# Transposed scores through a ring of three PSUM banks, the value sums turned by transposes in that ring, and scores four tiles ahead

**Profile.** How to read it: one execution, slowest core, us unless ns; L and a number is a source line. 1 busy time by engine, 2 the same in 40 slices (tenths; PEclk the granted TensorE clock), 3 DMA queues, 4 the chain that set the end, 5 groups by cost and what they waited for, 6 DMA issues and landing times. The chain is left out here.

```text
span 1527.9 us, 37601 instructions
## 1 busy us (share of the span) xinstructions
PE 1314.8 (86%) x14323; PEld 888.9 (58%) x14323; DVE 895.5 (59%) x2433; ACT 796.4 (52%) x1572; POOL 729.3 (48%) x1348
## 2 busy tenths in 40 slices
PE   5999999979999998425699707999999999999957
PEld 2677777737777776422377502566556566566535
DVE  5666566546566664674133245777777777777652
ACT  3455555545555554300123144777777777777643
POOL 1656666506666664005345522555555555555500
PEclk9999999999999999656799956999999999999978
DMA  7610000054000000270135355877777666666300
GB/s 223 93 37 2 2 2 2 2 102 65 2 2 1 3 2 1 54 264 32 55 79 102 54 123 167 271 236 209 224 207 212 189 190 201 190 195 192 120 2 28
DMA packets 116476, 158.02 MB, mean 103 GB/s; under 512 B 15480, under 2 KB 102392, under 8 KB 114880
## 3 DMA queue, kind: packets, MB, share of 16 engines
q1 hardware_dynamic: 109512, 150.74, 35.0%
q0 software_dynamic: 6784, 4.87, 2.4%
HBM read 87.73 MB, written 67.83 MB: 102 GB/s over the span
## 5 line engine op out<-in xcount | busy, mean ns | idle before, releaser
L410 ACT ACTIVATE t_Pt<-t_psT 128x512 f32<-128x512 f32 x512 | 278.4, 595 | 232.0 <-PE t_psT L304 232.0
L352 DVE CUSTOM_DVE_ANT_0 t_Z<-t_psS,a0b_L 128x1024 f32<-128x1024 f32 x256 | 310.2, 1220 | 147.6 <-issue 144.4
L375 POOL TENSOR_SCALAR t_Z<-t_Z,t_m 128x1024 f32<-128x1024 f32 x256 | 287.2, 1122 | 0.0
L304 PE MATMUL t_psT<-idf,t_Z 128*128 128x128 f32 x2048 | 278.4, 280 | 8.4 <-POOL t_Z L375 7.6
L846 ACT ACTIVATE t_Pt<-t_psT 128x512 f32<-128x512 f32 x384 | 215.6, 597 | 132.4 <-PE t_psT L666 66.0
L304 PEld LDWEIGHTS t_psT<-idf,t_Z 128*128 128x128 f32 x2048 | 223.1, 143 | 97.9 <-issue 52.2
L740 DVE TENSOR_REDUCE t_mm<-t_psS 128x1 f32<-128x640 f32 (+1 forms) x256 | 219.0, 856 | 78.8 <-PE t_psS L639 55.8
L639 PE MATMUL t_psS<-a1b_KT,a1b_QT 72*128 72x512 bf16 (+3 forms) x672 | 206.4, 336 | 2.5 <-DVE t_mm L741 2.4
L263 PE MATMUL t_psS<-a0b_KT,a0b_QT 72*128 72x512 bf16 x512 | 154.6, 384 | 5.1 <-PEq L78 3.3
L821 POOL TENSOR_SCALAR t_Zb<-t_Zb,t_neg 128x384 f32<-128x384 f32 (+1 forms) x256 | 138.9, 559 | 6.6
L653 PE MATMUL t_psT<-idf,t_Zb 128*128 128x128 f32 x704 | 135.4, 283 | 0.3 <-ACT t_Pt L846 0.2
(11 more groups left out here) (349 smaller groups left out, 1717.7 us busy)
## 6 DMA issues: line engine op xcount, KB each, us to landing
t_A<-relative_rows SPq DMA_DIRECT2D x192, 192.0 KB, 3.0
relative_rows<-t_rows SPq DMA_DIRECT2D x172, 192.0 KB, 2.4
relative_rows<-hT SPq DMA_DIRECT2D x84, 192.0 KB
t_A<-relative_rows SPq DMA_DIRECT2D x64, 128.0 KB, 2.6
a1b_QT<-query_parts SPq DMA_DIRECT2D x24, 192.0 KB
x_B<-in_b SPq DMA_DIRECT2D x1, 4096.0 KB
x_A<-in_a SPq DMA_DIRECT2D x1, 4096.0 KB
a0b_QT<-query_parts SPq DMA_DIRECT2D x6, 576.0 KB
```

The source lines that it names most:

```text
L304: last = nc.tensor.transpose(psT[:, half, k * P:(k + 1) * P], Z[:, j, kt * P:(kt + 1) * P], idf[:])
L352: nc.vector.tensor_tensor_reduce(out=Z[:, j, :], in0=psS[:, j % 2, :], in1=L[:, qt, :], scale=1.0, scalar=3e38, op0=ALU.add, op1=ALU.min, ...
L375: nc.gpsimd.tensor_scalar(Z[:, j, :], Z[:, j, :], -1.0, m[:, j:j + 1], ALU.mult, ALU.add).then_inc(s_sub, 1)
L410: nc.scalar.activation(Pt[:, qt % 2, j, half * (N // 2):(half + 1) * (N // 2)], psT[:, half, :], ACT.Exp).then_inc(s_exp, 1)
```

**Timings so far.**

| | before |
|---|---|
| median of 3 runs | 1530.0 us (1525.42 to 1530.15) |
| span of the profiled execution | 1527.9 us |
| TensorE matmul busy | 1314.8 us, 86% |
| VectorE busy | 895.5 us, 59% |
| ScalarE busy | 796.4 us, 52% |
| GpSimd busy | 729.3 us, 48% |
| granted TensorE clock, mean | 0.927 |

**Task.**

```
pre = silu(x @ Wpre + bpre)                       # b n 128
logits = einsum('bnc,bmc->bnm', pre, pre) / sqrt(c)
q, k, v = (x @ W).reshape(b, n, 16, 8).transpose(0, 2, 1, 3)   # Wq, Wk, Wv
score = einsum('bhnd,bhmd->bhnm', q, k) / sqrt(8)
attn = softmax(pi[0] * logits[:, None] + score, axis=-1)       # 1024 x 1024, 16 heads, 2 batches
out = einsum('bhnm,bhmd->bhnd', attn, v) -> b n 128
return out @ Wproj + bproj + residual
```

**Change tried.**

- `psT` has three banks in place of two; `psF` is gone. Each half of a step takes the next bank of this ring, and so does each fold. Who takes a bank waits for what used it last: a half's exponential or a fold's division.
- The fold transposes each 128 x 128 block of `Os` against the identity, in place of the product with the 128 x 36 matrix `fold`.
- Scores run four steps ahead of the transposes (before: three). `psS` still holds two steps.
- VectorE's division comes after its step u + 4, where u is the step behind which TensorE folds (before: after step u + 2).
- The loops run over the steps of all groups of heads, without the special first and last group.

```diff
-    idf, fold = con["idf"], con["fold4"]
+    RR, AHEAD = 3, 4
+    FOLDS = QUADS * QT_N // GRP
+    idf = con["idf"]
+    fold_tile = lambda c: (c + 1) * GRP * J + J + 1
+    folds_before = lambda u: sum(1 for c in range(FOLDS - 1) if fold_tile(c) < u)
+    half_item = lambda u, half: 2 * u + half + folds_before(u)
+    fold_item = lambda c: 2 * (fold_tile(c) + 1) + c if c < FOLDS - 1 else 2 * QUADS * NTILE + c
...
-        psT = ph.pb("psT", [P, 2, N // 2])
+        psT = ph.pb("psT", [P, RR, N // 2])
         psO = ph.pb("psO", [P, GRP * P])
-        psF = ph.pb("psF", [P, GRP, P])
...
+                held = {}
+                def take(n, kind, count):
+                    was, before = held.get(n % RR, ("", 0))
+                    held[n % RR] = kind, count
+                    if was == "half":
+                        pe.wait_ge(s_exp, before)
+                    if was == "fold":
+                        pe.wait_ge(s_div, before)
+                    return psT[:, n % RR, :]
...
+                    hq, qt, j = v // NTILE, v % NTILE // J, v % J
+                    if v == NTILE:
+                        pe.wait_ge(s_rest, 16 * (SPLIT + SPLIT * SPLIT))
+                    if v >= 2:
...
                         pe.wait_ge(s_z, v - 1)
...
-                        last = nc.tensor.matmul(psS[:, j % 2, k0:k0 + 512], QT[0:KR, hq * J + j, qt * P:(qt + 1) * P],
+                        last = nc.tensor.matmul(psS[:, v % 2, k0:k0 + 512], QT[0:KR, hq * J + j, qt * P:(qt + 1) * P],
                                                 KT[0:KR, hq * J + j, k0:k0 + 512], start=True, stop=True)
                     last.then_inc(s_s, 1)
...
+                def turned(u):
+                    pe.wait_ge(s_sub, u + 1)
+                    for half in range(2):
+                        out = take(half_item(u, half), "half", 2 * u + half + 1)
+                        for k in range(4):
+                            kt = half * 4 + k
+                            last = nc.tensor.transpose(out[:, k * P:(k + 1) * P], Z[:, u % J, kt * P:(kt + 1) * P], idf[:])
+                        last.then_inc(s_t, 1)
+                def values(g):
...
                     pe.wait_ge(s_exp, (g + 1) * J * 2)
                     if qt == 0:
                         pe.wait_ge(s_vh, hq + 1)
-                    if qt == GRP or (qt == 0 and not first):
...
+                    if g and g % GRP == 0:
+                        pe.wait_ge(s_os, g // GRP)
...
-                def to_rows(hq, o, first=False):
...
-                    pe.wait_ge(s_os, hq * 2 + (o + 1))
-                    if not first:
-                        pe.wait_ge(s_div, hq * 2 + o)
+                def to_rows(c):
+                    out = take(fold_item(c), "fold", c + 1)
+                    pe.wait_ge(s_os, c + 1)
                     for t in range(GRP):
-                        last = nc.tensor.matmul(psF[:, t, 0:J * W], Os[:, t * P:(t + 1) * P], fold[:], start=True, stop=True)
+                        last = nc.tensor.transpose(out[:, t * P:(t + 1) * P], Os[:, t * P:(t + 1) * P], idf[:])
                     last.then_inc(s_f, 1)
...
-                def quad(hq, first=False, final=False):
...
-
-                        pe.wait_ge(s_sub, u + 1)
-                        for half in range(2):
-                            if not (first and i == 0):
-
-                                pe.wait_ge(s_exp, u * 2 + (half - 1))
-                            for k in range(4):
-                                kt = half * 4 + k
-                                last = nc.tensor.transpose(psT[:, half, k * P:(k + 1) * P], Z[:, j, kt * P:(kt + 1) * P], idf[:])
-                            last.then_inc(s_t, 1)
-                        if i + 3 < NTILE:
-                            scores(hq, i + 3, u + 3)
-                        elif not final:
...
-                        if j == 1 and qt:
-                            values(hq, qt - 1, first)
-                        elif j == 1 and not first:
-                            values(hq - 1, QT_N - 1, False)
-                        if qt == 5 and j == 1:
-                            to_rows(hq, 0, first)
-                        if qt == 1 and j == 1 and not first:
-                            to_rows(hq - 1, 1)
-
...
-                for i in range(3):
-                    scores(0, i, i)
-                quad(0, first=True)
...
-                values(QUADS - 1, QT_N - 1, False)
-                to_rows(QUADS - 1, 1)
+                for v in range(AHEAD):
+                    scores(v)
+                for u in range(QUADS * NTILE):
+                    turned(u)
+                    if u + AHEAD < QUADS * NTILE:
+                        scores(u + AHEAD)
+                    if u % J == 1 and u > J:
+                        values(u // J - 1)
+                    for c in range(FOLDS - 1):
+                        if u == fold_tile(c):
+                            to_rows(c)
+                values(QUADS * QT_N - 1)
+                to_rows(FOLDS - 1)
...
-                def divide(hq, o):
...
-                    dve.wait_ge(s_f, hq * 2 + (o + 1))
-                    rows = psF[:, :, 0:J * W].rearrange("p t (j d) -> p t j d", d=W)
+                def divide(c):
+                    dve.wait_ge(s_f, c + 1)
+                    hq, o = c // 2, c % 2
+                    rows = psT[:, fold_item(c) % RR, :].rearrange("p (t j d) -> p t j d", t=GRP, j=J)
                     nc.vector.reciprocal(rz[:], rows[:, :, :, DH]).then_inc(s_rz, 1)
-                    dve.wait_ge(s_rz, hq * 2 + (o + 1))
-                    out = attn[:, b * QT_N + o * GRP:b * QT_N + (o + 1) * GRP, bass.ts(hq, J * DH)]
+                    dve.wait_ge(s_rz, c + 1)
+                    out = attn[:, b * QT_N + o * GRP:b * QT_N + (o + 1) * GRP, hq * J * DH:(hq + 1) * J * DH]
                     nc.vector.tensor_tensor(out.rearrange("p t (j d) -> p t j d", d=DH), rows[:, :, :, 0:DH],
...
-                        dve.wait_ge(s_s, u + 1)
...
-                        if qt == 5 and j == 3:
-                            divide(hq, 0)
-                        if qt == 1 and j == 3 and not first:
-                            divide(hq - 1, 1)
...
+                for u in range(QUADS * NTILE):
...
+                    dve.wait_ge(s_s, u + 1)
+                    nc.vector.memset(touch[:, 0, j:j + 1], 0.0)
+                    nc.vector.tensor_tensor_reduce(out=Z[:, j, :], in0=psS[:, u % 2, :], in1=L[:, qt, :], scale=1.0, scalar=3e38,
+                                                   op0=ALU.add, op1=ALU.min, accum_out=m[:, j:j + 1]).then_inc(s_z, 1)
+                    for c in range(FOLDS - 1):
+                        if u == fold_tile(c) + AHEAD:
+                            divide(c)
+                divide(FOLDS - 1)
...
-                def copy_out(hq, o, first=False):
...
-                    act.wait_ge(s_pv, hq * QT_N + (o + 1) * GRP)
-                    if not first:
-                        act.wait_ge(s_f, hq * 2 + o)
+                def copy_out(c):
+                    act.wait_ge(s_pv, (c + 1) * GRP)
+                    if c:
+                        act.wait_ge(s_f, c)
                     nc.scalar.activation(Os[:], psO[:], ACT.Copy).then_inc(s_os, 1)
...
-                        u = hq * NTILE + i
-                        qt, j = i // J, i % J
-                        if qt == 5 and j == 0:
-                            copy_out(hq, 0, first)
-                        if qt == 1 and j == 0 and not first:
-                            copy_out(hq - 1, 1)
...
+                for u in range(QUADS * NTILE):
+                    g, j = u // J, u % J
+                    if j == 0 and g > GRP and g % GRP == 1:
+                        copy_out(g // GRP - 1)
+                    if j == 0 and g >= 2:
+                        act.wait_ge(s_pv, g - 1)
+                    for half in range(2):
+                        act.wait_ge(s_t, u * 2 + (half + 1))
+                        nc.scalar.activation(Pt[:, g % 2, j, half * (N // 2):(half + 1) * (N // 2)], psT[:, half_item(u, half) % RR, :], ACT.Exp).then_inc(s_exp, 1)
+                copy_out(FOLDS - 1)
```

More of the change, by code:

```diff
@@ L256, in _, with scores @@
             def _(pe):
-                def scores(hq, i, v):
-                    qt, j = i // J, i % J
-                    if not (type(v) is int and v < 2):
+                held = {}
[7 more added lines that the diff above has]
+                    return psT[:, n % RR, :]
+                def scores(v):
+                    hq, qt, j = v // NTILE, v % NTILE // J, v % J
+                    if v == NTILE:
+                        pe.wait_ge(s_rest, 16 * (SPLIT + SPLIT * SPLIT))
+                    if v >= 2:
                         pe.wait_ge(s_z, v - 1)
                     for k0 in (0, 512):
-                        last = nc.tensor.matmul(psS[:, j % 2, k0:k0 + 512], QT[0:KR, hq * J + j, qt * P:(qt + 1) * P],
```

(60 more changed lines are left out.)

**Outcome.** The edit saved 2.5% of the run time.

The changed kernel takes 1490.4 us (median of 4, 1486.1 to 1492.5) against 1529.5 us for the kernel before (median of 4 by then): a ratio of 0.9748, 95% interval 0.9729 to 0.9767. It is 39 us faster, where 18 us were forecast, and lies outside the range of 1506 to 1521 us.

A forecast was written before the change was run, and what follows sets the result against it. TensorE was taken to set the pace in the first layer's attention, busy 49.55 of 50 us. Fold 6, stall 8 and short waits 4 sum to 18 us: 1530 to 1512 us, range 1506 to 1521.

The forecast's parts named there:

- 0.37 us is the stream of the score matmuls, not a wait: In the first layer's attention, the 0.37 us per tile without weight loads is score matmuls streaming, so no real wait.
- The third bank takes away waits for ScalarE, of which hardly any show: Transposes' waits for ScalarE to free a bank: the third bank removes them, but hardly any show; no gain counted.
- The short waits for GpSimd: TensorE's 82 waits for GpSimd: scores one tile earlier should remove the last 6 us of them; 4 us counted.
- The stall behind the fold: TensorE waits 0.95 us where 0.37 is normal, as VectorE's division delays a ready tile; moving it saves 14 x 0.58 = 8 us.
- The fold as transposes: Four plain transposes, about 0.43 us, replace the fold's eight TensorE instructions, 0.80 us; 16 folds x 0.37 = 6 us saved.
- The danger named: Later division keeps its ring slot closed; transposes wait 1.3 us at 14 folds, about 1548 us if other gains fail; slower 0.04.

**Why the prediction got the direction right and half of the size.**

**The main cause.** Of the 39 us, 22 come from the steps themselves: a group of four went from 7.62 to 7.27 us, and there are 64 groups. A step is one query tile of one head. Two round trips had held TensorE there, nearly equally long. One runs through ScalarE: transposes, exponential, and back to the bank that it frees. It held 75 of 82 steps of the kernel before, whose first weight load started 0.11 us behind an exponential's end. The other runs from scores through VectorE and GpSimd to the transposes three steps later. Over the first three steps of a group it allows 4.22 us, and the first allows 4.28. The third bank breaks the first, the fourth step of lead loosens the second. Each alone is worth little: with three banks and three steps ahead a group took 7.57 us, with two banks and four steps ahead 7.62 us, and with both 7.27 us. In time, the lead of four alone gave nothing (1520.6 us against 1519.6 us without it, both with the division moved), and with three banks it gave 19 us (1509.6 to 1490.4 us).

**The step that failed: "0.37 us is the stream of the score matmuls, not a wait".** It was a wait, for the exponential that frees the bank, and the prediction put the third bank, which ends it, at nothing. The gap was read as the price of the stream because it had nearly the same length in most steps and the profile gave "issue" as its end. A round trip in steady state is just as regular. The length of the stream fitted by chance: the load started 0.47 us after the first score matmul, and the two matmuls, which start 0.22 us apart, stream for 0.44 us by an estimate from that distance. What tells them apart is the other engine's end: 199.94 us plus 0.60 us for one exponential, and the weight load 0.11 us later. Where the distance to the scores differs from step to step, the distance to the exponential doesn't: 0.47 and 0.53 us behind the scores' second load in the kernel before, and 0.42 to 0.48 us in the changed kernel with its transposes made to wait again for the exponential of the same half one step earlier, but 0.11 us behind the exponential in both. When the wait is over early enough, the first weight load of the transposes starts while the second score matmul still streams, 0.22 us behind the scores' second weight load. The Trainium skill says in "TensorE: Matmul & The Clock Gate", section "The mechanism", that TensorE pulls a weight load ahead of matmuls in flight when it goes to the background weight buffer. The trace after agrees in that the load starts at 0.22 us, together with the second score matmul; into which buffer it goes the trace doesn't show. A load that still waits for a semaphore is not drawn ahead, as the 0.47 us of the kernel before show.

**"The third bank takes away waits for ScalarE, of which hardly any show".** They don't show by name: the profile puts 0.7 us of the transposes' idle time on ScalarE, because the gaps stand as "issue" or, in one step of four, as GpSimd. With that wait put back into the changed kernel and all three banks left in place, the kernel took 1517.3 us, 27 us more, of which some came from the extra wait itself. The Trainium skill, "Perfetto Trace Analysis", section "Summary: the profiler window per engine type", has the propagation of a semaphore as hidden from the profile for TensorE. The trace agrees: the weight load of a step's second half starts 0.05 us behind the end of the exponential that releases it, and no row tells what fills that time.

**The short waits for GpSimd, counted as 4 us.** They weren't that. The gap of 0.43 us in one step of four stayed with scores four steps ahead and two banks, where GpSimd had finished 3.4 us before. It comes from ScalarE, which has one wait more ahead of the first exponential of a group, so that its round trip is 1.46 us and not 1.40. The reason given for the gain was wrong, and the true gain of the lead, which came only together with the third bank, was 22 us where 4 were counted.

**The stall behind the fold, 8 us.** Right. The fold turns the value sums to rows, and VectorE's division behind it held up the next scores, which lay ready. With only the division moved one step later the kernel before took 1519.6 us, 10 us less, and the trace puts 14 x 0.57 = 8 us on it.

**The fold as transposes, 6 us.** Right in kind and nearly in size. Put back as a product it costs the changed kernel 7 us (1497.4 against 1490.4 us).

**The danger named, a division that comes later and so keeps a bank of the ring closed.** It didn't come. All 85 steps looked at in the changed kernel start early behind their scores, and so does the one whose bank the division frees: at one fold the division ended at 243.22 us, and that step's first load started at 243.53 us:

```profile
242.93 0.29 DVE L346 TENSOR_TENSOR xr<-t_psT,t_rz 128x128 f32<-128x128 f32 x1
```

Together: 22.4 us for the steps, 8.0 for the stall and 7.3 for the fold are 37.7 us by the traces, of 39.1 us measured. This takes every group and fold as the median one. The rest lies within the spread of single runs and wasn't looked for, and the rewritten loops weren't measured by themselves.

**What to carry to other kernels.**

A gap that is equally long in every step is not yet a fixed price: lay the end of every engine that the waiting instruction waits for beside its start, and see which distance stays constant in steps whose other distances differ. A busy share near 99% of an engine whose ends are modelled says little; measure the length of one repeat of its work. Where two round trips are nearly equally long, breaking one of them shows almost nothing (0.05 us of a group here), so a trial of each alone could have thrown both away; add up the length of every round trip before a lead or a further buffer is given up.

**What the runs showed of the hardware.**

- In these kernels a load of weights goes under a running matmul only where its waits are over: the first weight load of the transposes stood 0.22 us behind the scores' second load in the changed kernel and 0.47 or 0.53 us behind in the kernel before.
- A second wait in front of the same instruction has a price. A weight load released through its own wait started 0.05 us behind the end of the exponential or subtraction, one released through a separate wait instruction ahead of it 0.11 us behind. With one more wait in ScalarE's queue the first exponential of a group started 0.48 us behind the fourth weight load of its half, the others 0.42 us.
- The weight loads of the value products start 0.42 us behind the end of those of the scores in every kernel here, though the exponentials that they wait for had ended over 2 us before, and the first transposes behind them start 0.20 us behind their end. These two gaps, 0.62 us of a group, are not removed by the change; their cause was not tested.
